# Layer statistics of x taken tile by tile where x is made, shared weights fetched in the norm, and BF16 inversions

### What does this kernel compute?

```python
x = x + tanh(g_xattn[0]) * xattn0(ctx, ctx, layernorm(x), mask)   # 16 heads of 16
x = x + tanh(g_ffn[0])   * ffn0(layernorm(x))     # 16 experts, top 2, capacity 250, and 2 shared experts
x = x + tanh(g_xattn[1]) * xattn1(layernorm(x), ctx, lens)        # 16 heads of 64, RMS norms
x = x + tanh(g_ffn[1])   * ffn1(layernorm(x))     # 8 experts, top 2, layer norm of its own at the end

def layernorm(x):  # mean and variance over the 256 values of a token
    return (x - mean) / sqrt(var + eps)

def ffn0(x):
    logits = x @ gate_w
    topi = top_k(softmax(logits) + gate_b, 2);  weights = logits[topi]
    # each expert keeps its 250 tokens of largest weight: a token's rank among them is counted
    ...
    return sum over kept experts of weights * swiglu(x) + mean over 2 shared experts of swiglu(x)
```

### Which lines change?

1. bn_stats of a tile of x runs in the attention behind the addition that finishes the next tile, and in the first combination one group late; the norms take only the tiles that are left (one or two), in a buffer that lives as long as the kernel.
2. The shared weights are requested by the norm ahead of the routing, and the store and the reading back of the router's results are requested at the start of the shared phase. There the first four of 64 rankings' places are left empty and the second part of the first group takes three each instead of two. The phase's loops are unrolled, with constant addresses and waits; two input splits are told apart by two semaphores, and the first layers' weights are split ahead of the last.
3. The placing of tokens handles both choices in one instruction instead of two.
4. In both inversions the one-hots are BF16; the token's number is told as tile and row, in two halves of one matmul's columns, one of them made by GpSimd, and matmuls start when half of the larger one-hot is there.

```diff
@@ norm_phase
-                with dve.Fori(0, B) as i:
-                    nc.vector.bn_stats(stats[:, i, :], core.x[:, i, :]).then_inc(stats_done, 1)
-                dve.wait_ge(stats_done, CREDIT + B)
+                for t in range(known, B):
+                    nc.vector.bn_stats(stats[:, t, :], core.x[:, t, :]).then_inc(stats_done, 1)
+                dve.wait_ge(stats_done, CREDIT + B - known)
@@ both attentions, add_output(b)
                     nc.vector.scalar_tensor_tensor(core.x[:, b, :], ...).then_inc(x_done, 1)
+                    if b:
+                        dve.wait_ge(x_done, b)
+                        nc.vector.bn_stats(core.stats[:, b - 1, :], core.x[:, b - 1, :])
@@ combine_phase, between the sums of a group and its addition to x
+                    if layer == 0 and group:
+                        last = range((group - 1) * GROUP, group * GROUP)
+                        dve.wait_ge(summed, CREDIT + group * GROUP * PER)
+                        for t in last:
+                            v.bn_stats(core.stats[:, t, :], core.x[:, t, :])
@@ program
-                        norm_phase(core, "norm_f0", (ins["L0_ffn_gate_w"], None, logits0))
-                        route_phase(core, 0, logits0[:], weights, slots, place, ranking=ranking, following=given)
+                        norm_phase(core, "norm_f0", (ins["L0_ffn_gate_w"], None, logits0), given, known=B - 1)
+                        route_phase(core, 0, logits0[:], weights, slots, place, ranking=ranking)
...
-            norm_phase(core, "norm_a1", following=given)
+            norm_phase(core, "norm_a1", following=given, known=B - 2)
...
-            norm_phase(core, "norm_f1", (ins["L1_ffn_router_w"], ins["L1_ffn_router_b"], logits1))
+            norm_phase(core, "norm_f1", (ins["L1_ffn_router_w"], ins["L1_ffn_router_b"], logits1), known=B - 1)
@@ Ranking: taken out of route_phase, called by the shared phase
+    def store(self, sync):
+        for q in range(5):
+            sync.dma_start(self.core.bounce[q].rearrange("h p m -> p h m"), self.turned[:, q]).then_inc(self.bounced, 16)
+    def load(self, sync):
+        sync.wait_ge(self.bounced, 16 * 5)
...
     def select(self, pe, n, u):
         number, tile, k, half = self.which(n, u)
-        pe.wait_ge(self.ranked, CREDIT + number)
+        if number == 0:
+            pe.wait_ge(self.back, 16 * 9)
+        else:
+            pe.wait_ge(self.ranked, number)
...
-            last = self.nc.tensor.matmul(self.ps[0:S, a, 0:400], self.hotT[:, k, bass.ds(tile * S, S)],
+            last = self.nc.tensor.matmul(self.ps[0:S, a, 0:400], self.hotT[:, k, tile * S:(tile + 1) * S],
@@ shared_phase
+        SPLITS = [(n, s) for s in range(SHARED) for n in range(2)] + [(2, s) for s in range(SHARED)]
+        def ranks_up(n, j):
+            if n == 0:
+                return [j - NH // 2] if j >= NH // 2 else []
+            return [j]
+        def ranks_down(n, t):
+            per, first = (3, NH // 2) if n == 0 else (2, NH)
+            return [first + per * t + u for u in range(per)]
+            @block.sync
+            def _(sync):
+                ranking.store(sync)
+                ranking.load(sync)
...
-                with pe.Fori(0, B // Q // 2) as i:
-                    for q in range(2):
-                        n = 2 * i + q
+                for n in range(B // Q):
...
-                            ranking.select(pe, n, j)
+                        for u in ranks_up(n, j):
+                            ranking.select(pe, n, u)
...
-                with dve.Fori(0, B // Q) as i:
+                for i in range(B // Q):
@@ invert_phase
-        hot_lo, hot_hi = ph.sb("hot_lo", [S, 2 * B, LO]), ph.sb("hot_hi", [S, 2 * B, HI])
+        hot_lo = ph.sb("hot_lo", [S, 2 * B, LO], BF16)
+        hot_hi, hot_ts = ph.sb("hot_hi", [S, 2 * B, HI]), ph.sb("hot_ts", [S, 2 * B, 2, HI], BF16)
...
+                pool.tensor_scalar(hot_ts[:, :, 1, :], hot_hi[:], ss[:, 0:1], None, ALU.mult).then_inc(s_ready, 1)
...
-                v.tensor_tensor(hot_lo[:], spread(lo_row[:, 0:LO], 2 * B), bcast(lo, LO), ALU.is_equal).then_inc(hot_ready, 1)
-                step.then(v.tensor_tensor(hot_hi[:], spread(lo_row[:, 0:HI], 2 * B), bcast(hi, HI), ALU.is_equal))
+                v.tensor_tensor(hot_hi[:], spread(lo_row[:, 0:HI], 2 * B), bcast(hi, HI), ALU.is_equal).then_inc(hi_ready, 1)
+                dve.wait_ge(hi_ready, 1)
                 for k in range(2):
-                    h = hot_hi[:, k * B:(k + 1) * B, :]
-                    v.tensor_tensor(h, h, bcast(ids[:], HI), ALU.mult).then_inc(hot_ready, 1)
+                    half = slice(k * B, (k + 1) * B)
+                    v.tensor_tensor(hot_ts[:, half, 0, :], hot_hi[:, half, :], bcast(ts[:], HI), ALU.mult).then_inc(t_ready, 1)
+                for k in range(2):
+                    half = slice(k * B, (k + 1) * B)
+                    v.tensor_tensor(hot_lo[:, half, :], spread(lo_row[:, 0:LO], B), bcast(lo[:, half], LO), ALU.is_equal).then_inc(lo_ready, 1)
...
                 for j in range(2 * B):
-                    last = nc.tensor.matmul(psI[0:LO, 0:HI], hot_lo[:, j, :], hot_hi[:, j, :], start=j == 0, stop=j == 2 * B - 1)
+                    pe.wait_ge(lo_ready, j // B + 1)
+                    last = nc.tensor.matmul(psI[0:LO, 0:2 * HI], hot_lo[:, j, :], hot_ts[:, j].rearrange("p a h -> p (a h)"),
+                                            start=j == 0, stop=j == 2 * B - 1)
```

More of the change, by code:

```diff
@@ L191, in __init__ @@
         self.counts = sb("counts", [S, 2, 2, B])
-        self.trash, self.r1, self.r2 = sb("trash", [P, 1]), sb("r1", [S, B]), sb("r2", [S, B])
-        self.temps = sb("temps", [S, 5, B])
+        self.trash, self.r = sb("trash", [P, 1]), sb("r", [S, 2, B])
+        self.temps = sb("temps", [S, 5, 2, B])
+        self.turned = sb("turned", [P, 5, 2, S], BF16)
+        self.bounced, self.back = (core.nc.alloc_semaphore(f"ranking_{n}") for n in ("bounced", "back"))
+    def store(self, sync):
[3 more added lines that the diff above has]
+        sync.wait_ge(self.bounced, 16 * 5)
+        view = self.core.bounce.rearrange("q h (t e) m -> q e (h t) m", e=E0)
+        for part in range(3):
+            rows = slice(part * E0, (part + 1) * E0)
+            sync.dma_start(self.wT[rows].rearrange("e (t m) -> e t m", m=S), view[part]).then_inc(self.back, 16)
+            for k in range(2):
+                sync.dma_start(self.hotT[rows, k, :].rearrange("e (t m) -> e t m", m=S), view[3 + k]).then_inc(self.back, 16)
     def use(self, ph, weights):
         self.ps, self.weights = ph.ps("psR", [P, 2, 512]), weights
-        self.selected, self.ranked, self.passed = ph.sem("selected"), ph.sem("ranked"), ph.sem("passed")
+        self.selected, self.ranked, self.passed = ph.plain("selected"), ph.plain("ranked"), ph.plain("passed")
     def which(self, n, u):
@@ L215, in compare @@
         number, tile, k, half = self.which(n, u)
-        dve.wait_ge(self.selected, CREDIT + number + 1)
+        dve.wait_ge(self.selected, number + 1)
         self.nc.vector.scalar_tensor_tensor(
-            self.above[:].rearrange("p (a m) -> p a m", a=2), self.ps[0:S, :, 0:400], self.weights[:, k, bass.ds(tile, 1)],
-            self.before[:, bass.ds(N - tile * S + half * self.HALF, self.HALF)].rearrange("p (a m) -> p a m", a=2),
-            ALU.subtract, ALU.is_gt, accum_out=self.counts[:, half, k, bass.ds(tile, 1)]).then_inc(self.ranked, 1)
+            self.above[:].rearrange("p (a m) -> p a m", a=2), self.ps[0:S, :, 0:400], self.weights[:, k, tile:tile + 1],
+            self.before[:, N - tile * S + half * self.HALF:N - tile * S + (half + 1) * self.HALF].rearrange("p (a m) -> p a m", a=2),
+            ALU.subtract, ALU.is_gt, accum_out=self.counts[:, half, k, tile:tile + 1]).then_inc(self.ranked, 1)
@@ L223, in place @@
     def place(self, v, step, slots, place):
[L225 to L244, removed]
@@ new lines, in place @@
+        weights, r = self.weights, self.r[:]
+        t0, t1, t2, t3, rank = (self.temps[:, k] for k in range(5))
+        step.then(v.tensor_tensor(rank, self.counts[:, 0], self.counts[:, 1], ALU.add))
+        step.then(v.tensor_scalar(t1, rank, float(HALF0), None, ALU.is_ge))
+        step.then(v.scalar_tensor_tensor(place[:, 0], t1, -float(HALF0), rank, ALU.mult, ALU.add))
+        step.then(v.scalar_tensor_tensor(t2, r, -2.0, t1, ALU.mult, ALU.add))
+        step.then(v.tensor_scalar(t3, rank, float(CAP0), 2.0 * E0, ALU.is_ge, ALU.mult))
@@ new lines, in place @@
+        step.then(v.scalar_tensor_tensor(place[:, 1], t2, 2.0 * E0, t3, ALU.add, ALU.add))
+        step.then(v.tensor_scalar(t0, r, -float(CAP0), float(E0 * CAP0), ALU.mult, ALU.add))
+        step.then(v.tensor_tensor(t0, t0, rank, ALU.add))
+        step.then(v.tensor_scalar(t1, rank, float(CAP0), None, ALU.is_lt))
+        step.then(v.tensor_scalar(t0, t0, self.trash[0:S, :], None, ALU.subtract))
+        step.then(v.tensor_tensor(t0, t0, t1, ALU.mult))
```

(93 more changed lines are left out.)

60 lines of the change are left out of this document (23 added, 37 removed).

### Where does the old version spend its time?

The page is one execution under the profiler, slowest core; times in us unless marked ns, Lnnn a source line. Parts: engine busy times, 40 slices in busy tenths (PEclk is TensorE's granted clock), DMA queues, the critical chain, the costliest instruction groups (busy, mean ns, idle before and its releaser), DMA issues. The chain is left out here.

```text
span 2035.0 us, 43168 instructions
## 1 busy us (share of the span) xinstructions
PE 1624.1 (80%) x15006; PEld 1326.3 (65%) x15006; DVE 1294.4 (64%) x3086; ACT 1019.9 (50%) x2524; POOL 910.8 (45%) x788
## 2 busy tenths in 40 slices
PE   1899998359966997038999999999999546999940
PEld 1777776347756997026777777777777436999940
DVE  3577777646672885556565666556665464888865
ACT  1677775232212654035666566666566223777720
POOL 1555552110002553536445655455653104777743
PEclk9899999579986999559999999999999856999975
DMA  2100000120004674310000000000000014666722
GB/s 65 33 26 19 26 26 3 32 77 1 0 0 134 194 215 120 93 66 16 9 9 9 9 9 16 9 9 9 9 9 2 1 32 169 213 224 231 228 59 69
DMA packets 72556, 126.23 MB, mean 62 GB/s; under 512 B 16894, under 2 KB 52458, under 8 KB 67242
## 3 DMA queue, kind: packets, MB, share of 16 engines
q1 hardware_dynamic: 54890, 63.07, 10.3%
q0 software_dynamic: 17472, 60.60, 9.7%
HBM read 108.95 MB, written 14.64 MB: 61 GB/s over the span
## 5 line engine op out<-in xcount | busy, mean ns | idle before, releaser
L1146 DVE CUSTOM_DVE_ANT_0 L_xattn_wq<-attn_psS,attn_off 100x361 f32<-100x361 f32 x256 | 135.3, 529 | 223.0 <-PE attn_psS L1005 222.9
L1093 ACT ACTIVATE L_xattn_wo<-L_xattn_wq,attn_least 100x361 f32<-100x361 f32 x256 | 153.0, 598 | 135.2 <-DVE attn_least L1146 134.6
L1272 POOL TENSOR_TENSOR attn_rms<-attn_rms,minus_half 128x16 f32<-128x16 f32 (+1 forms) x64 | 186.6, 2916 | 5.3
L1941 DVE TENSOR_TENSOR experts_hid_low<-experts_whole,experts_hid_high 128x256 fp32r<-128x256 f32 (+1 forms) x224 | 162.2, 724 | 31.5 <-ACT experts_hid_high L1885 28.5
L679 ACT ACTIVATE attn_probs<-attn_masked,attn_least 100x361 f32<-100x361 f32 x256 | 151.5, 594 | 22.3 <-DVE attn_least L726 14.4
L732 DVE COPY attn_probsT<-attn_psT 128x300 f32<-128x300 f32 x224 | 96.1, 464 | 54.4 <-PE attn_psT L590 54.4
L726 DVE CUSTOM_DVE_ANT_0 attn_masked<-attn_psS,attn_off 100x361 f32<-100x361 f32 x256 | 120.9, 524 | 11.4 <-PE attn_psS L580 11.4
L1011 PEld LDWEIGHTS attn_psT<-identity,L_xattn_wo 100*128 100x128 f32 (+1 forms) x768 | 80.8, 151 | 68.8 <-issue 65.7
L1152 DVE COPY attn_probsT<-attn_psT 128x300 f32<-128x300 f32 x256 | 119.1, 465 | 1.3 <-PE attn_psT L1011 1.2
L1751 POOL DMA_INDIRECT experts_xs<-rows_dram,tokens x72 | 82.3, 1143 | 78.9 <-issue 48.7
L1131 DVE TENSOR_REDUCE attn_sums<-L_xattn_wq 128x8 f32<-128x512 f32 (+2 forms) x128 | 85.0, 673 | 51.0 <-ACT L_xattn_wq L1067 51.0
(11 more groups left out here) (359 smaller groups left out, 5570.8 us busy)
## 6 DMA issues: line engine op xcount, KB each, us to landing
experts_ew_raw<-in_L_ffn_ew_dram SPq DMA_DIRECT2D x48, 512.0 KB, 7.4
attn_ctx_raw<-in_ctx_dram SPq DMA_DIRECT2D x32, 361.0 KB, 3.1
results_dram<-experts_ys SPq DMA_DIRECT2D x20, 256.0 KB
results_dram<-experts_ys SPq DMA_DIRECT2D x16, 250.0 KB
rows_dram<-x_normed SPq DMA_DIRECT2D x2, 1600.0 KB
shared_w<-in_L_ffn_sw_dram SPq DMA_DIRECT2D x6, 512.0 KB, 6.4
x_tokens<-in_x_dram SPq DMA_DIRECT2D x1, 1600.0 KB
out_dram<-x_tokens SPq DMA_DIRECT2D x4, 400.0 KB
```

The lines of the kernel that those rows point to most:

```text
L1093: nc.scalar.activation(probs[:, i % 4, :], masked[:, i % 2, :], ACT.Exp, bias=least[:, h:h + 1], scale=-1.0, accum_out=total[:, h:h + 1]). ...
L1146: nc.vector.tensor_tensor_reduce(masked[:, i % 2, :], psS[i % 2][0:S, 0:KEYS], off[:, b % 2, :], 1.0, 3e38, ALU.add, ALU.min, least[:, h:h ...
L1272: pool.tensor_tensor(rms[0:rows, t, :], rms[0:rows, t, :], core.half[0:rows, 0:HEADS], ALU.pow).then_inc(rms_ready, 1)
L1941: v.tensor_tensor(hid[n % 2][1][:, f, :], whole[:, m % 4, :], hid[n % 2][0][:, f, :].bitcast(F32), ALU.subtract).then_inc(split, 1)
```

### What were the times without the change?

| | us |
|---|---|
| time before, median of 3 (2040.14 to 2042.31) | 2042.22 |
| profiled execution, its own time | 2036.8 |
| its span in the profile | 2035.0 |
| TensorE matmul / weight load busy | 1624.1 / 1326.3 |
| VectorE / ScalarE / GpSimd busy | 1294.4 / 1019.9 / 910.8 |

### Did it help?

Change in run time: -2.7%.

The changed kernel takes 1985.24 us (median of 4, 1983.19 to 1987.72) against 2041.57 us before (the median of four; the 2042.22 us above is that of three of them): 0.9725 of the time, 95% interval 0.9709 to 0.9742, so 56.3 us less (51.3 us between the two profiled executions, 2035.0 and 1983.7 us of span; why these differ by 5 us is told below).

What follows compares the result with a forecast made beforehand. TensorE was taken as over 94% busy in both attentions and the shared stage, with serial chains of short instructions between them; 20 - 4 + 19 + 10 + 12.5 + 10 = 67 us less gives 1974 us, range 1958 to 1991.

Steps and rivals of the forecast that it cites:

- Statistics: Ahead of three norms: 15, 14 and 15 of 16 tiles' statistics leave, at 0.49 us each; about 20 us won.
- Statistics inside the attentions: Thirty tiles' statistics move into both attentions, where TensorE may wait for a later mask; 4 us charged of possible 13.
- The shared experts' start: Shared stage's start: weights already there, round trip hidden behind four chunks; TensorE starts near 412.5 us, 19 us won.
- Unrolled loops and constant addresses in the shared stage: 64 rankings' weight loads, idle 18.8 us in "issue": with what lies idle behind them, 10 us less.
- Inversions: BF16 takes a third of 13.7 us, placing both choices at once saves 3: first inversion 12.5 us, second 10.
- The way to no gain: Unrolled shared stage (166 us) stalls on longer code, loses 45%; with statistics delaying the attentions' masks, about 2055 us.

### Why the prediction held, and where its sum was off

The forecast was 1974 us, 67 us less, between 1958 and 1991; measured were 1985.24 us, 56.3 us less (ratio 0.9725, 0.9709 to 0.9742). The main cause of the gain is that three kinds of stretch in which TensorE waited behind a serial chain were cut: the statistics ahead of three norms by 22.2 us, the start of the shared experts by 17.7 us, and the two inversions by 22.5 us. Undone one at a time, they cost 9.9 us (statistics back in the norms, which keep their unrolled loop), 17.9 us (weights requested late again) and 22.2 us (one-hots in float32 again).

- **Statistics, 20 us forecast: right in size, but in part by another way.** Taking 15, 14 and 15 of the 16 tiles out of three norms was to win them. The three distances from the last addition to the first normalised tile fell by 7.4, 7.5 and 7.4 us, and the combination's last stretch grew by 1.5. The norm that was not to gain, the first, won 3.0 us, mostly since its sixteen statistics take 5.33 us as sixteen instructions in a row and took 7.83 in a loop; the forecast had not looked for that. The same share sits in the other norms. With the statistics put back in the norms and the loop left unrolled, the distance behind the first attention is 12.9 us, against 15.7 before and 8.4 in the changed kernel: 2.8 of its 7.4 us are the unrolled loop, 4.6 the moving. The kernel took 1995.13 us then, 9.9 us more, which is what moving the statistics is worth after its cost in the first attention.
- **Statistics inside the attentions, 4 us charged of 13 possible: right in size, and all of it in one place.** Thirty statistics moved into the two attentions. The first attention's step from batch to batch grew from 17.7 to 18.0 us, 0.3 us of the 0.42 us that a statistic takes; the second attention's stayed at 43.1 us. VectorE in the first attention before, then after, and in the second after:

```profile
271.87 0.48 DVE L749 SCALAR_TENSOR_TENSOR x_tokens<-attn_psP,gates,x_tokens 100x256 f32<-100x256 f32 x1 [0.66 <-PE attn_psP L566]
289.55 0.48 DVE L749 SCALAR_TENSOR_TENSOR x_tokens<-attn_psP,gates,x_tokens 100x256 f32<-100x256 f32 x1 [0.66 <-PE attn_psP L566]
```

```profile
276.28 0.48 DVE L768 SCALAR_TENSOR_TENSOR x_tokens<-attn_psP,gates,x_tokens 100x256 f32<-100x256 f32 x1 [0.66 <-PE attn_psP L585]
276.68 0.42 DVE L771 BATCH_NORM_STATS2 x_stats<-x_tokens 100x6 f32<-100x256 f32 x1
294.29 0.48 DVE L768 SCALAR_TENSOR_TENSOR x_tokens<-attn_psP,gates,x_tokens 100x256 f32<-100x256 f32 x1 [0.66 <-PE attn_psP L585]
```

```profile
1176.17 0.48 DVE L1189 SCALAR_TENSOR_TENSOR x_tokens<-attn_psP,gates,x_tokens 100x256 f32<-100x256 f32 x1
1219.28 0.48 DVE L1189 SCALAR_TENSOR_TENSOR x_tokens<-attn_psP,gates,x_tokens 100x256 f32<-100x256 f32 x1
```

  What the first attention lacks is not VectorE's time on average (221.5 of 299 us busy) but time ahead of the mask, on which TensorE waits there. The waits of TensorE for it, from 46 to 360 us, before and after (sum in us, times, longest):

```profile
PE attn_psS L580 <- DVE attn_least L726: 6.7, 16, 2.0
```

```profile
PE attn_psS L599 <- DVE attn_least L745: 11.0, 16, 2.0
```

  16 waits grew by 4.3 us together. With the statistics put back in the norms the sum is 6.8 us and the attention as long as before, so this is shown and not only argued.
- **The shared experts' start, 19 us forecast: 17.7, right.** The step behind it, that the weights have to be there early and the rankings' round trip through DRAM has to be hidden, is shown by moving one at a time. With the weights alone requested early, in the kernel before, the first matmul came 4.2 us sooner and the kernel took 2039.96 us, its old time within the noise; with the round trip alone hidden it came 1.0 us later than before, and the kernel took 2003.09 us, 17.9 more than with both. The requests stood one behind the other, but each wait alone held the casts until 16.5 (round trip) or 24.0 us (weights) behind the router's transposes, so that either one hid most of the gain of moving the other.
- **Unrolled loops and constant addresses in the shared stage, 10 us forecast: this step failed.** From the first matmul to the last sum the stage took 164.5 us before and 166.9 after, so the term that was to win 10 us lost 2.4. The forecast read 18.8 us of "issue" ahead of the rankings' weight loads as the price of addresses from registers; with constant ones it is 19.0. A semaphore increment of TensorE between the wait and the matmul was not it either: without it the kernel took 1984.03 us, within the spread of the changed kernel. The idle time goes with the rankings themselves, which come behind a wait and change the data type to BF16 and back; which of the two makes it stays open.

  Why the stage grew: the four rankings taken from the first four chunks went to the second part of the first group of tokens. Sums of the first group's tiles, with three rankings to a tile, and of the second's, with two (VectorE's timeline after):

```profile
448.65 0.42 DVE L1702 TENSOR_SCALAR shared_acc<-shared_psY 100x256 f32<-100x256 f32 x1
453.90 0.42 DVE L1702 TENSOR_SCALAR shared_acc<-shared_psY 100x256 f32<-100x256 f32 x1
490.89 0.42 DVE L1702 TENSOR_SCALAR shared_acc<-shared_psY 100x256 f32<-100x256 f32 x1
494.99 0.42 DVE L1702 TENSOR_SCALAR shared_acc<-shared_psY 100x256 f32<-100x256 f32 x1
```

  5.25 us a tile against 4.10: 1.15 us for each of four, 4.6 us in all, where a ranking between chunks had cost 0.66 (2.86 us a chunk against 2.20 without). The first part of the group got 2.2 us of that back (22.5 us instead of 24.7). The second parts of the three later groups became 0.2 to 0.4 us shorter each, 0.9 in all: the most that unrolled loops can have won there. The last 1.0 us is TensorE's clock. Behind a wait for a ranking the granted clock falls from full (2.4 GHz) to half (1.2 GHz) for 3.4 us (the ranking's matmuls with the wait ahead of them; then a row of the view by stretches: length, busy times of PE, PEld, DVE, ACT and POOL, and the clock, 0.51):

```profile
436.98 0.51 PE L230 MATMUL shared_psR<-ranking_wT,ranking_hotT 48*100 48x400 bf16 x2 [1.27 <-DVE ranking_above L238]
...
437.50:440.90 3.40, 3.40 (x14) 2.54 (x15) 1.94 (x4) 0.00 (x0) 0.09 (x1) 0.51 0.00 0
```

  The first group's second part takes 23.4 us here, and 22.4 us with the weights requested late, where the same wait of 1.27 us is followed by no fall of the clock. In the kernel before, a wait of 1.07 us at the same place is followed by none either. Why it falls in the one and not in the others stays open.
- **Inversions, 12.5 and 10 us forecast: 13.0 and 9.5, right.** These are one-hot tensors multiplied on TensorE, in BF16 instead of float32; a third of the matmuls' 13.7 us was an estimate without a row. They fell to 3.8 us in the first inversion and 2.5 in the second. With float32 again the first inversion ended 9.7 us later and the second 10.6, so the data type holds 20 us; the placing of both choices at once takes 3.2 us instead of 6.1, the 3 us that the forecast gave it.
- **The way to no gain** (an unrolled shared stage that stalls on longer code) did not come: the stage grew by 2.4 us, for the reasons above. Its price does not come out of its own terms either: 45% of 166 us is 75 us, which with the other gains left gives 2059 us and not 2055, and more with the statistics' delay.

So of the 67 us forecast (its terms add up to 67.5), the 12.4 us between the 10 us that the shared stage was to win and the 2.4 us that it lost are what the sum had too much; the first norm's 3.0 us it had too little. The profiled executions differ by 51.3 us and not by 56.3 since the kernel before, in its profiled execution (2036.8 us against a median of 2041.57), came from the first transpose of the first norm to the first addition of the first attention in 65.1 us, where the changed kernel took 69.5. That is not the change: the kernel before with early weights, which is the same up to there, took 69.4 us, and the other runs 65.2 to 69.1. It goes with TensorE's clock: the first matmuls on 362 columns there, near 51 to 55 us, stand 0.17 us apart in the profiled execution of the kernel before and 0.30 in that of the changed kernel; the first record of the full clock comes at 53.6 us in the one and at 75.7 in the other.

### What carries over to other kernels?

Look between the well-filled stages for chains in which one engine works alone, and move what needs no earlier result (a load, a statistic of a finished tile) into the stage before; where a stage waits for two things, moving one wins at most its distance to the other (here 4.2 us or nothing, against 17.7 for both). Ask what the receiving stage waits for, not how busy its engine is: the same 0.42 us instruction was free in one attention and cost 0.3 us a batch in the other. Don't book "issue" idle time as the cost of loops or addresses before a row from an unrolled stage shows the same matmul without it.

### What did the runs show of the hardware that was not expected?

VectorE and GpSimd slow each other down in the shared phase's start. The six subtractions that split the weights, and GpSimd's splits of x, before (one after the other) and after (at the same time):

```profile
422.53 1.87 POOL L1595 TENSOR_TENSOR shared_x_low<-x_normed_T,shared_x_high 128x800 fp32r<-128x800 f32 x1
424.35 0.85 POOL L1593 CAST shared_x_high<-x_normed_T 128x800 fp32r<-128x800 f32 x1
425.27 1.87 POOL L1595 TENSOR_TENSOR shared_x_low<-x_normed_T,shared_x_high 128x800 fp32r<-128x800 f32 x1
...
429.06 6.90 DVE L1649 TENSOR_TENSOR shared_w_low<-shared_w,shared_w_high 128x1024 fp32r<-128x1024 f32 x6 [21.66 <-ACT shared_w_high L1632]
```

```profile
407.73 1.87 POOL L1636 TENSOR_TENSOR shared_x_low<-x_normed_T,shared_x_high 128x800 fp32r<-128x800 f32 x1
409.54 1.84 POOL L1634 CAST shared_x_high<-x_normed_T 128x800 fp32r<-128x800 f32 x1
411.47 2.75 POOL L1636 TENSOR_TENSOR shared_x_low<-x_normed_T,shared_x_high 128x800 fp32r<-128x800 f32 x1
...
407.86 10.84 DVE L1689 TENSOR_TENSOR shared_w_low<-shared_w,shared_w_high 128x1024 fp32r<-128x1024 f32 x6 [1.83 <-ACT shared_w_high L1674]
```

A subtraction takes 1.22 us alone. Beside GpSimd the six take from 1.21 to 2.91 us: the first three 2.82, 1.86 and 2.91, and the last three, which start behind GpSimd's end, 1.21 each. GpSimd's second cast takes 1.84 us instead of 0.85. So the first matmul comes 5.8 us behind the first cast instead of 3.7. In the second inversion it shows as well: the larger one-hot took 4.43 us in one piece and takes 7.30 in two, 5.10 for the half beside a GpSimd multiplication of 4.81 us and 2.28 for the half behind it; the first half held TensorE up until 1634.67. In float32 the two halves take the same 5.10 and 2.28 us, so it is not the data type. The Trainium skill's page "SBUF — State Buffer", section "SBUF: two separate sides", says that a VectorE instruction with two inputs in SBUF and a GpSimd instruction that reads SBUF hold a shared pair of ports one at a time, and that the other one waits; this trace agrees in kind, as both of these VectorE instructions read two tensors from SBUF and both engines got longer.

The 32 float32 matmuls of the first inversion cost the same 13.7 us with 64 columns as with 32, and the weight loads beside them fill 13.5 us of it in both; in BF16 the matmuls take 3.8 us. The second inversion's, with 128 columns of weights instead of 125 and 80 columns instead of 64, take less in BF16, 2.5 us, and as much in float32, 13.9. The Trainium skill's page "FP8 and Floating Point Precision" counts four passes through the array for true FP32; the trace shows two records to a call, and 3.6 times the time of BF16 in the first inversion and 5.6 times in the second, so it does not show the four by itself.
